# Attention scores and masks as four matmuls of 32 output rows each, with diagonal blocks trimmed per group

## What was changed

Each score matmul with 128 output rows becomes four with 32 output rows each, on the four column groups of TensorE, in both kinds of units. The mask matmul is cut likewise. In diagonal blocks each group of 32 rows computes only the columns that it can see: in max units the scores of group j are 96 - 32j columns narrower and its mask 32j columns narrower, in exp units the scores of group j begin 32j columns later. The order of the units is unchanged.

```diff
--- before.py
+++ after.py
@@ -867,14 +867,19 @@
                         pe.wait_ge(qk_loaded[g], (b + 1) * 16 * 2 * NP6)
                     if not (isinstance(b, int) and n == 0 and i < BANKS):
                         pe.wait_ge(s["max_taken"], upto(b, g, N_MAX, bank_free(i, N_MAX)))
-                    for j, h in enumerate(heads):
-                        out = ps_m[i % BANKS][:, j * kw:(j + 1) * kw]
-                        ins = nc.tensor.matmul(out, qs[g][0:KROWS, h, q * P:(q + 1) * P],
-                                               ks[g][0:KROWS, h, k0:k0 + kw], start=True, stop=True,
-                                               skip_group_check=True)
-                        if k0 + kw == (q + 1) * P:
-
-                            ins = nc.tensor.matmul(out[:, kw - P:kw], ident_b[:, :], mask[:, :], start=False,
+                    diag = k0 + kw == (q + 1) * P
+                    for e, h in enumerate(heads):
+                        out = ps_m[i % BANKS][:, e * kw:(e + 1) * kw]
+                        for j in range(4):
+                            w = kw - P + 32 * j + 32 if diag else kw
+                            ins = nc.tensor.matmul(out[32 * j:32 * j + 32, 0:w],
+                                                   qs[g][0:KROWS, h, q * P + 32 * j:q * P + 32 * j + 32],
+                                                   ks[g][0:KROWS, h, k0:k0 + w], start=True, stop=True,
+                                                   skip_group_check=True)
+                        for j in range(4 if diag else 0):
+
+                            ins = nc.tensor.matmul(out[32 * j:32 * j + 32, kw - P + 32 * j:kw],
+                                                   ident_b[:, 32 * j:32 * j + 32], mask[:, 32 * j:P], start=False,
                                                    stop=True, skip_group_check=True)
                     ins.then_inc(s["max_scores"], 1)
 
@@ -894,11 +899,14 @@
                         pe.wait_ge(m_loaded[g % 2], (b * 2 + g // 2 + 1) * 48)
                     if not (isinstance(b, int) and n == 0 and i < BANKS):
                         pe.wait_ge(s["exp_done"], upto(b, g, N_EXP, bank_free(i, N_EXP)))
-                    for j, h in enumerate(heads):
-                        ins = nc.tensor.matmul(ps_e[i % BANKS][:, j * w:(j + 1) * w],
-                                               ks[g][0:KROWS + 3, h, k * P:(k + 1) * P],
-                                               qs[g][0:KROWS + 3, h, k * P + q0:k * P + q0 + w],
-                                               start=True, stop=True, skip_group_check=True)
+                    for e, h in enumerate(heads):
+                        for j in range(4):
+
+                            c0 = 0 if q0 else 32 * j
+                            ins = nc.tensor.matmul(ps_e[i % BANKS][32 * j:32 * j + 32, e * w + c0:(e + 1) * w],
+                                                   ks[g][0:KROWS + 3, h, k * P + 32 * j:k * P + 32 * j + 32],
+                                                   qs[g][0:KROWS + 3, h, k * P + q0 + c0:k * P + q0 + w],
+                                                   start=True, stop=True, skip_group_check=True)
                     ins.then_inc(s["exp_scores"], 1)
 
                 def pv(b, g, k, c):
```

## The computation

```python
x = x + attn_a(layernorm(x))      # the stage that the change touches
x = x + ffn(layernorm(x))         # fp4-quantised operands
x = x + attn_b(layernorm(x))      # rope, sparse mask
x = x + ffn(layernorm(x))

def attn_a(x):                    # 16 heads of 16, T = 1024
    Q, K, V = split(x @ W_qkv.T + b_qkv)
    scores = einsum('bhqd,bhkd->bhqk', Q, K) / sqrt(16)
    attn = softmax(scores + causal)           # -inf above the diagonal
    return einsum('bhqk,bhkd->bhqd', attn, V) @ W_o.T + b_o
```

## The kernel as it stood

| | us |
|---|---|
| median of 3 runs | 3470.35 (3468.43 to 3479.18) |
| the profiled execution's own time | 3477.08 |
| its span in the profile | 3475.4 |
| TensorE matmul busy | 3238.5 (93%), 22540 instructions |
| TensorE weight load busy | 1965.8 (57%) |
| VectorE busy | 2632.0 (76%) |
| ScalarE busy | 1736.9 (50%) |
| GpSimd busy | 1130.8 (33%) |

### Its profile

The page is one execution under the profiler, slowest core; times in us unless marked ns, Lnnn a source line. Parts: engine busy times, 40 slices in busy tenths (PEclk is TensorE's granted clock), DMA queues, the critical chain, the costliest instruction groups (busy, mean ns, idle before and its releaser), DMA issues. The chain is left out here.

```text
span 3475.4 us, 68174 instructions
## 1 busy us (share of the span) xinstructions
PE 3238.5 (93%) x22540; PEld 1965.8 (57%) x22540; DVE 2632.0 (76%) x5407; ACT 1736.9 (50%) x3363; POOL 1130.8 (33%) x1888
## 2 busy tenths in 40 slices
PE   4979999999999979999997977999999979999999
PEld 2643444444444347777774544555556546777776
DVE  6538888888888759999995995555565548999997
ACT  3644666666666633333333653555555543333333
POOL 2452222222222222222223664444444442222222
PEclk9998999999999989999998998999999989999999
DMA  4764333333333122222223655444444522222221
GB/s 116 236 204 90 84 83 84 84 84 84 83 84 84 36 74 88 83 88 84 88 71 109 207 194 127 105 113 111 102 106 106 113 61 83 83 88 84 88 84 55
DMA packets 390580, 350.25 MB, mean 101 GB/s; under 512 B 111814, under 2 KB 331846, under 8 KB 390214
## 3 DMA queue, kind: packets, MB, share of 16 engines
q1 hardware_dynamic: 390342, 347.10, 37.5%
HBM read 210.12 MB, written 135.27 MB: 99 GB/s over the span
## 5 line engine op out<-in xcount | busy, mean ns | idle before, releaser
L814 DVE TENSOR_REDUCE aA_nmax<-bank 128x1 f32<-128x512 f32 (+3 forms) x1216 | 715.8, 656 | 166.7 <-PE bank L872 88.1
L853 ACT ACTIVATE aA_prob<-bank 128x512 f32<-128x512 f32 (+1 forms) x1216 | 605.4, 586 | 292.9 <-PE bank L898 292.0
L1211 DVE TENSOR_REDUCE aB_nmax<-bank 128x2 f32<-128x512 f32 (+1 forms) x512 | 324.9, 657 | 207.6 <-PE bank L1305 200.4
L872 PE MATMUL bank<-aA_ks,aA_qs 96*128 96x512 bf16 (+3 forms) x1536 | 447.3, 335 | 36.8 <-DMA aA_ks<-parts_A 20.5
L898 PE MATMUL bank<-aA_qs,aA_ks 99*128 99x512 bf16 (+3 forms) x1536 | 406.0, 330 | 6.2 <-DMA aA_qs<-aA_rows 4.5
L1274 ACT ACTIVATE aB_prob<-bank 128x512 f32<-128x512 f32 (+1 forms) x512 | 271.6, 571 | 135.4 <-PE bank L1305 131.3
L917 PE MATMUL bank<-aA_prob,aA_vq 128*32 128x512 f32 (+3 forms) x3072 | 316.7, 507 | 0.0
L797 POOL TENSOR_TENSOR aA_spare<-aA_spare 128x1 f32<-128x1 f32 x256 | 49.7, 194 | 762.4 <-ACT aA_prob L853 762.4
L1305 PE MATMUL bank<-aB_ks,aB_qs 96*128 96x256 bf16 (+3 forms) x2048 | 245.5, 258 | 30.4 <-DMA aB_own<-own_d 28.4
L872 PEld LDWEIGHTS bank<-aA_ks,aA_qs 96*128 96x128 bf16 x1536 | 148.8, 98 | 204.5 <-DVE aA_nmax L814 121.8
L898 PEld LDWEIGHTS bank<-aA_qs,aA_ks 99*128 99x128 bf16 x1536 | 124.6, 97 | 233.7 <-ACT aA_prob L853 145.3
(11 more groups left out here) (242 smaller groups left out, 6596.6 us busy)
## 6 DMA issues: line engine op xcount, KB each, us to landing
parts_A<-pA_part SPq DMA_DIRECT2D x96, 256.0 KB, 3.3
aA_qs<-parts_A SPq DMA_DIRECT2D x192, 128.0 KB, 3.9
aA_ks<-parts_A SPq DMA_DIRECT2D x192, 128.0 KB, 4.0
parts_B<-pB_part SPq DMA_DIRECT2D x96, 256.0 KB, 2.6
aB_qs<-parts_B SPq DMA_DIRECT2D x192, 128.0 KB, 3.9
aB_ks<-parts_B SPq DMA_DIRECT2D x192, 128.0 KB, 4.1
o_A<-aA_o_sb SPq DMA_DIRECT2D x32, 512.0 KB, 3.1
o_B<-aB_o_sb SPq DMA_DIRECT2D x32, 512.0 KB, 3.1
```

The costliest lines, as they stand in the source:

```text
L814: nc.vector.tensor_reduce(dst, src, AX.X, ALU.max, negate=True).then_inc(s["max_taken"], 1)
L853: nc.scalar.activation(dst, src, ACT.Exp, scale=SCALE).then_inc(s["exp_done"], 1)
L872: ins = nc.tensor.matmul(out, qs[g][0:KROWS, h, q * P:(q + 1) * P], ks[g][0:KROWS, h, k0:k0 + kw], start=True, stop=True, skip_group_check ...
L1211: nc.vector.tensor_reduce(dst, src, AX.X, ALU.max, negate=True).then_inc(s["max_taken"], 1)
```

## On the chip

Faster: a run takes 1.6% less time than it did.

| | before | after |
|---|---|---|
| median | 3474.44 us | 3419.55 us (3419.3 to 3421.84, 4 runs) |
| ratio | | 0.9844 (95% interval 0.9825 to 0.9864) |
| span in the profile | 3475.4 us | 3417.9 us |
| first to last values product of the stage | 931.9 us | 880.1 us |

The change saves 55 us, 1.6%.

A forecast was written before the change was run, and what follows sets the result against it. TensorE, 98% busy, was taken to set the pace in the first attention stage. Form changes 2.9 plus diagonals 1.3 less set costs 1.3 gave 2.9 us per group; after waits 2.0 × 32 = 64 us, so 3406 us, range 3365 to 3530.

The forecast's parts named there:

- A round trip between the forms: First attention stage: full-width to narrow matmuls and back loses 0.24 us; 12 values calls per group, up to 2.9 us.
- Four narrow matmuls run side by side: First attention stage: a set of four needs 0.07 us to start, under its streaming time in all but the narrowest.
- The charge of 0.01 us per set: Cost set against the gains for more weight loads and matmuls: 128 sets per group, 1.3 us.
- The rival: Column groups cannot load weights while streaming: each set pays 0.05 us, 2.2 us per group, 3540 us; slower overall 0.24.
- The max units' diagonals: Diagonal blocks of the max units: 32 units save 96 columns each, 1.3 us per group.
- the exp units' nothing: Diagonal blocks of the exp units: no gain, since their first column group stays full width.
- TensorE loses 2.9 us per group: First attention stage: TensorE's net saving per group of four heads, after the cost of extra matmuls, is 2.9 us.
- a third comes back as waits: First attention stage: about a third of TensorE's saving returns as waits for VectorE, leaving 2.0 us per group.
- The sum: Whole kernel: 2.0 us saved in each of 32 groups, 64 us, giving 3406 us.

## Review

### Why the prediction was right

The main cause of the outcome is that TensorE, the engine that set the pace in the first attention stage, no longer changes between full-width matmuls and matmuls on column groups. The values products were on column groups already, the scores around them were not. With scores and masks on column groups but not a single column trimmed, the kernel took 3443.3 us against 3474.6 before: 31 of the 55 us. Trimming the diagonal blocks gave about 24 more, down to 3419.6 us.

- **A round trip between the forms costs 0.24 us, and up to 12 of them per group go.** Right in mechanism and near in the price, too high in the count. With full-width masks put between narrow scores, each change showed as 0.10 us in the timeline, 0.2 us for the round trip, and the kernel took 194.5 us more for 1024 added round trips. In the changed kernel a values call of 512 columns went from 1.03 to 0.86 us and the full-width unit before it from 0.31 to 0.22, 0.26 us for the round trip. But only nine go per group, as the last four values calls of a group follow one another. That makes about 2.3 us and not 2.9. The Trainium skill, TensorEngine Tiling (Array Packing), Key Properties, says that changing the tiling mode drains TensorE; the traces here agree, with 0.10 us lost at each change among the masks.
- **Four narrow matmuls run side by side and start fast enough.** Right: sets of 512 columns follow one another at 0.22 us, as single full-width matmuls did. The charge of 0.01 us per set, 1.3 us per group, has no counterpart there and was too high. The rival, that a column group cannot take its next weights while it streams (3540 us), fell with the same number. The Trainium skill, same page, Instruction Overhead, gives each matmul about 60 cycles, an estimated 25 ns at 2.4 GHz; narrow sets of four here start every 40 ns, 10 ns per matmul, and the measurement decides.
- **The max units' diagonals save 1.3 us per group and the exp units' nothing.** The first half is right where TensorE sets the pace: a diagonal block with its mask went from 0.28 to 0.24 us, the time of 96 columns, and 32 of them make 1.3 us. In the kernel as it runs, most of it went to waits: with the max units alone trimmed, a group at full clock took 27.8 us against 28.2 without any trimming. The second half was near the truth as well. With the exp blocks alone put back to full width the kernel took 3433.6 us, 14 more than with them trimmed, but groups at full clock took 27.76 us with and without the exp trimming; the stage's 7.9 us of difference go with 17 us more at the lower clock, and 5 us lie in a stage that is the same in both. The reasoning, that a set lasts as long as its widest member, is not shown: the trimmed sets' own starts do come closer, and the units behind them lose most of it again.
- **TensorE loses 2.9 us per group, and a third comes back as waits.** Near in total: with the waits for VectorE and the row load taken out of both kernels, they took 3425.6 and 3339.3 us, a difference of 86 us or 2.7 us per group. That the sum came so close is partly luck. The form changes were put 0.6 us too high, and the charge for the sets 1.3 us too high, which work against each other; the savings that the timelines show, 2.3 and 1.3 us, add up to 0.9 us more than the 2.7 that were found, and where these 0.9 us go was not resolved. In the real kernels 55 us were left, so 31 us or 36% came back. The prediction gave no working for its third, so that share is luck too, and it named only VectorE. With VectorE's maximum halved in both the change was worth 50 us, not more, because the load of the rows with the maxima became the wait (1.2 us per group). The wait belongs to the chain maximum, transpose, row load, first exp unit. That the order covers this chain with a fixed amount of TensorE work, which has become shorter, is the likely reason and was not tested by itself.
- **The sum.** 64 us were forecast and 55 measured (3406 against 3419.6 us): 2.0 us per group were expected to stay, and 1.7 did.

### What to carry to other kernels

Where matmuls on column groups are mixed with full-width ones, count the changes of form as the program orders them: each cost about 0.10 us here, as much as 240 streamed columns, and up to 0.17 after an fp32 values call, while making all of the matmuls narrow cost nothing at 512 columns. Once all are narrow, causal blocks can be trimmed per 32 rows. Here that paid in full where all four column groups lost the same number of columns, and hardly where the first kept its full width. When the busiest engine is sped up under a fixed order, some of the gain returns as waits, a third in this kernel. Look for them at the places where one group hands over to the next, and for latency chains there and not only for the second busiest engine. And before a difference of 10 us is put down to an edit, compare the granted clock and the stages that the edit does not touch.

### What the runs showed of the hardware that was not expected

- Four bf16 matmuls on the four column groups that lose 32 columns each from one to the next had their next set start earlier (40 instead of 55 ns at 128 columns, 196 instead of 219 at 512), but the units behind them took longer, and a group of heads at full clock took 27.76 us either way. Where scores and mask together left each column group equally long, the 96 columns saved came off in full, 0.28 to 0.24 us.
- The kernel with full-width masks between narrow scores ran with a granted clock of 0.95 in a stretch where the untrimmed one had 1.00, although its TensorE was shown busy for all of the 600 us. The changes of form leave no idle time in the busy column, but the clock was lower; why was not tested. Groups without a fall of the clock took 32.9 us there, and most of those with one 37.
- TensorE's busy share overstated how far it set the pace: the changed kernel's 26.1 busy us per group fell to 25.1 when the waits were taken out, with nearly the same matmuls (96 rows instead of 99 in the exp units). About 0.2 us of this is the granted clock, 0.99 against 1.00. In the kernel before, at 1.00 in both cases, 28.7 fell to 28.1.
